# Splitting the experts' down weights during the first batch and parking both parts in memory

### What is the reference?

```python
mod = (silu(c) @ wmod).reshape(2, 6, 1, 512)
sa, ca, ga, sb, cb, gb = ...            # the gates ga, gb are floored at 0.25 in size
h = layernorm(x) * (1 + ca) + sa
q, k, v = elu(h @ Wq.T) + 1, elu(h @ Wk.T) + 1, h @ Wv.T      # 16 heads of 32
kv = sum_t k v ; z = 1 / (q . sum_t k + 1e-6)
x = x + ga * ((q kv z) @ Wo.T)
h = layernorm(x) * (1 + cb) + sb
combine = top-2 softmax of (h / |h|) @ router_w
x = x + gb * sum_e combine[:, e] * (h @ Wa[e] @ Wb[e])
```

### Which lines change?

The weights `wb` are loaded early, into the space of modulation weights that are used up. ScalarE splits off the high parts behind tiles 4 and 5 of the first batch, VectorE makes the low parts in four pieces in tiles 5, 6 and 7, and both parts are stored to memory as they are made. After the last q they are loaded to where the dense steps read them. ScalarE's split of the first m and GpSimd's clearing of `no_rows`, which lie in the same space, wait for the stores. The load of tile 10's x goes ahead of that of `wa_f`.

```diff
+    wb_raw = at("wb_raw", [P, E, C], F32, U_AT)
+    wb_lo_first = at("wb_lo_first", [P, E, C], F32R, U_AT)
+    wb_hi_first = at("wb_hi_first", [P, E, C], F32R, U_AT + E * ROW)
...
+    wb_kept = [nc.dram_tensor(f"wb_kept{n}", [P, E, C], F32, kind="Internal").ap() for n in range(2)]
...
@@ SyncE
             sp.dma_start(wa_raw[:], chunked(wa)).then_inc(wa_in, 16)
+            sp.wait_ge(mod_ready, 4)
+            sp.dma_start(wb_raw[:], wb.rearrange("e r c -> r e c")).then_inc(wb_in, 16)
             sp.dma_start(xq[:, TB:NT, :], x_t[:, TB:NT, :]).then_inc(x_in[3], 16)
+            for g in range(NB):
+                e = slice(g * EPB, (g + 1) * EPB)
+                sp.wait_ge(wb_hi_ready, g + 1)
+                sp.dma_start(wb_kept[0][:, e, :], f32(wb_hi_first[:, e, :])).then_inc(wb_kept_out, 16)
+                sp.wait_ge(wb_ready, 2 * g + 2)
+                sp.dma_start(wb_kept[1][:, e, :], f32(wb_lo_first[:, e, :])).then_inc(wb_kept_out, 16)
...
             sp.wait_ge(q_mm, NT)
-            sp.dma_start(wb_raw[:], wb.rearrange("e r c -> r e c")).then_inc(wb_in, 16)
+            sp.wait_ge(wb_kept_out, 16 * 2 * NB)
+            sp.dma_start(f32(wb_hi[:]), wb_kept[0]).then_inc(wb_hi_in, 16)
+            sp.dma_start(f32(wb_lo[:]), wb_kept[1]).then_inc(wb_lo_in, 16)
+            reload_x(TB + 2)
             sp.wait_ge(attn_mm, TG)
             sp.dma_start(wa_f[:], chunked(wa)).then_inc(wa_in, 16)
-            reload_x(TB + 2)
             reload_x(TB + 3)
@@ GpSimd, routing_constants
+                pool.wait_ge(wb_kept_out, 16 * 2 * NB)
                 nc.gpsimd.memset(no_rows[:], 0).then_inc(route_step, 1)
@@ ScalarE
+            def split_wb(g):
+                act.wait_ge(wb_in, 16)
+                act.wait_ge(mod_acc_ready, 4 * B)
+                e = slice(g * EPB, (g + 1) * EPB)
+                nc.scalar.activation(wb_hi_first[:, e, :], wb_raw[:, e, :], ACT.Copy).then_inc(wb_hi_ready, 1)
...
             with act.Fori(2, 5) as t:
                 tile(t, t, d=B * t)
+            split_wb(0)
             tile(GA + 1, GA + 1)
+            split_wb(1)
             for i in (TB - 2, TB - 1):
                 tile(i)
             sum_k_out(0)
             phi_parts_k(TB)
+            act.wait_ge(wb_kept_out, 16 * 2 * NB)
             split_m(0)
...
             split_hT(dense(TG + 1))
-            split_wb(0)
             split_sT(TG)
             copy_logits_T(TG + 1)
-            split_wb(1)
             split_qz(TG + 2)
@@ VectorE
+            def rest_of_wb(piece):
+                dve.wait_ge(wb_hi_ready, piece // 2 + 1)
+                here = slice(piece * EPB // 2, (piece + 1) * EPB // 2)
+                nc.vector.tensor_tensor(wb_lo_first[:, here, :], wb_raw[:, here, :], f32(wb_hi_first[:, here, :]),
+                                        ALU.subtract).then_inc(wb_ready, 1)
...
             def tile(i, b, d=None, row=None, gates=(), wo=None, pieces=()):
                 next_norm(i + 1, b)
                 phi_k(i)
...
                 if wo is not None:
                     gate_wo(wo)
+                for piece in pieces:
+                    rest_of_wb(piece)
                 rest_of_hT(i + 1)
                 phi_q(i)
...
-            tile(TB - 3, 0, gates=(0,))
-            tile(TB - 2, 0, gates=(1,))
+            tile(TB - 3, 0, gates=(0,), pieces=(0,))
+            tile(TB - 2, 0, gates=(1,), pieces=(1,))
...
-            tile(TB - 1, 1, wo=0)
+            tile(TB - 1, 1, wo=0, pieces=(2, 3))
             mask_kv(0)
...
-            norm_2(TG + 2, (lambda: rest_of_wb(0),))
-            rest_of_wb(1)
+            norm_2(TG + 2)
             rest_of_hT(dense(TG + 2))
@@ TensorE, first_experts_down
-                pe.wait_ge(wb_hi_ready, 2)
+                pe.wait_ge(wb_hi_in, 16)
...
-                    if e % (EPB // 2) == 0:
-                        pe.wait_ge(wb_ready, 2 * e // EPB + 1)
+                    if e == 0:
+                        pe.wait_ge(wb_lo_in, 16)
                     last = mm(ffn_ps[:], sT_hi[:, e, :], wb_lo[:, e, :], start=False, stop=(e == E - 1))
```

More of the change, by code:

```diff
@@ L81, in adaln_block @@
     wb_lo = at("wb_lo", [P, E, C], F32R, WQKV_AT + E * ROW)
-    wb_raw = at("wb_raw", [P, E, C], F32, WQKV_AT + E * ROW)
     META = 4
@@ L323, in adaln_block @@
         wb_hi_ready, wb_ready = sem("wb_hi_ready"), sem("wb_ready")
+        wb_kept_out, wb_hi_in, wb_lo_in = sem("wb_kept_out"), sem("wb_hi_in"), sem("wb_lo_in")
         logit_T_mm, logits_T_ready = sem("logit_T_mm"), sem("logits_T_ready")
@@ L826, in copy_logits_T @@
                 nc.scalar.activation(logits_T[:], misc_ps[0:2 * E, 0:P], ACT.Copy).then_inc(logits_T_ready, 1)
[L828 to L832, removed]
             def split_sT(n):
@@ L1077, in floor_gate_row, with tile @@
                 floor_gate(g, n, e)
-            def tile(i, b, d=None, row=None, gates=(), wo=None):
+            def tile(i, b, d=None, row=None, gates=(), wo=None, pieces=()):
                 next_norm(i + 1, b)
@@ L1333, in rest_of_s @@
                 last.then_inc(sT_lo_ready, 1)
[L1335 to L1341, removed]
             def gate_ffn(n):
```

### What did one profiled run look like?

How to read it: one execution, slowest core, us unless ns; L and a number is a source line. 1 busy time by engine, 2 the same in 40 slices (tenths; PEclk the granted TensorE clock), 3 DMA queues, 4 the chain that set the end, 5 groups by cost and what they waited for, 6 DMA issues and landing times.

```text
span 434.4 us, 6883 instructions
## 1 busy us (share of the span) xinstructions
PE 406.6 (94%) x2131; PEld 326.1 (75%) x2131; DVE 340.6 (78%) x738; ACT 161.5 (37%) x338; POOL 185.8 (43%) x225
## 2 busy tenths in 40 slices
PE   5999999899999999999998898979999999999996
PEld 2578777787778888888766676767887887877876
DVE  6778878878598999999999988887637637637796
ACT  1836555334323432332343251134443443442101
POOL 0044443433554654674660423172374374462211
PEclk9999999999999999999999899999999999999999
DMA  7999200000131032211222930035145145142934
GB/s 275 387 388 394 105 0 0 0 2 0 33 129 48 26 48 27 34 42 24 50 45 49 372 42 5 24 75 147 42 154 150 49 151 171 28 137 78 365 139 146
DMA packets 26225, 47.60 MB, mean 110 GB/s; under 512 B 6541, under 2 KB 6925, under 8 KB 26192
## 3 DMA queue, kind: packets, MB, share of 16 engines
q1 hardware_dynamic: 20848, 34.82, 25.4%
q0 software_dynamic: 4192, 10.26, 8.1%
q10 hardware_dynamic: 1152, 2.10, 1.3%
HBM read 36.51 MB, written 12.50 MB: 113 GB/s over the span
## 4 chain that ended last, share of the span: by engine, by line
PE 44%; DVE 28%; issue 11%; ACT 7%; POOL 5%; DMA 4%; ACTq 0%; SPq 0%; POOLq 0%; DVEq 0%
PE bank L1512 13%; PE bank L1682 4%; PE bank L1750 3%; DMA x_blk<-h_rows,meta_blk 3%; PE bank L1723 3%; PE bank L1724 2%; DVE bn L1006 2%; DVE den L1135 2%; ACT hT_hi L710 2%; DVE h L1025 2%; DVE q_ksum L1133 2%; PE bank L1673 2%; DVE xq L1154 2%; PE bank L1759 2%; PE bank L1760 2%
## 5 line engine op out<-in xcount | busy, mean ns | idle before, releaser
L1512 PE MATMUL bank<-w_hi,hT_hi 128*128 128x512 f32 x192 | 56.4, 415 | 0.0
L1512 PE MATMUL bank<-w_lo,hT_hi 128*128 128x512 f32 x192 | 51.8, 391 | 0.1
L1512 PE MATMUL bank<-w_hi,hT_lo 128*128 128x512 f32 x192 | 51.7, 391 | 0.0
L524 POOL TENSOR_SCALAR var_eps<-mean_var 128x1 f32<-128x1 f32 x24 | 14.9, 619 | 80.8 <-DVE mean_var L1009 80.2
L1512 PEld LDWEIGHTS bank<-w_lo,hT_hi 128*128 128x128 f32 x192 | 36.0, 188 | 8.6 <-DVE w_lo L1034 0.5
L1512 PEld LDWEIGHTS bank<-w_hi,hT_lo 128*128 128x128 f32 x192 | 36.0, 188 | 8.2 <-DVE hT_lo L1030 0.3
L622 POOL DMA_INDIRECT parts<-y_blk,meta_blk x23 | 23.8, 1035 | 40.5 <-DVE y_blk L1257 36.8
L1512 PEld LDWEIGHTS bank<-w_hi,hT_hi 128*128 128x128 f32 x192 | 33.4, 189 | 6.1 <-issue 1.4
L545 POOL TENSOR_TENSOR k_acc<-k_acc,k_sb 128x512 f32<-128x512 f32 x14 | 24.3, 1738 | 24.0 <-DVE k_sb L1060 24.0
L1025 DVE SCALAR_TENSOR_TENSOR h<-h,rstd,mods 128x512 f32<-128x512 f32 x24 | 24.6, 1023 | 9.8 <-POOL rstd L526 9.4
L614 POOL DMA_INDIRECT x_blk<-h_rows,meta_blk x23 | 23.8, 1033 | 15.0 <-DMA meta_blk<-slots 9.5
(11 more groups left out here) (225 smaller groups left out, 1004.6 us busy)
## 6 DMA issues: line engine op xcount, KB each, us to landing
xq<-x SPq DMA_DIRECT2D x18, 256.0 KB, 4.1
wmod_raw<-wmod SPq DMA_DIRECT2D x4, 1024.0 KB, 15.0
part<-parts SPq DMA_DIRECT2D x16, 256.0 KB, 5.4
out<-xq SPq DMA_DIRECT2D x15, 256.0 KB, 2.6
wmod_raw<-wmod SPq DMA_DIRECT2D x4, 512.0 KB, 5.3
wo_f<-wo SPq DMA_DIRECT2D x2, 1024.0 KB, 11.0
wa_raw<-wa SPq DMA_DIRECT2D x1, 2048.0 KB, 17.0
xq<-x SPq DMA_DIRECT2D x1, 2048.0 KB, 19.6
```

Of the source, the lines that this page charges most:

```text
L1512: last = mm(dst, part[:, cols(k)], w_of(k), start=(part is hi and w_of is w_hi_of and k == 0), stop=(part is passes[2][0] and w_of is pass ...
```

### How fast was the old version?

| | |
|---|---|
| time, median of 3 runs | 436.83 us |
| the profiled execution | 436.27 us, span 434.4 us |
| busy PE / VectorE (DVE) / ScalarE (ACT) / GpSimd (POOL) | 406.6 / 340.6 / 161.5 / 185.8 us |
| chain that ended last, by engine | PE 44%, DVE 28%, issue 11%, ACT 7%, POOL 5%, DMA 4% |
| sum of k on GpSimd (L545) | 14 operations, mean 1738 ns |
| load of wb, 2048 KB | issued at 236.6 us, landed after 10.0 us |
| stores of out, 256 KB | 2.6 us from issue to landing |
| DMA moved | 47.60 MB |

### What did the forecast say?

VectorE was taken to set the pace where work is removed, with a tight order where it is added. 436.8 us plus 2.7 lost minus 1.7 gained gave 437.8 us, range 435.8 to 439.0.

### What happened to the run time?

About level: a run takes 0.26% more time than it did.

The changed kernel takes 437.62 us (median of 12 executions, 435.79 to 438.54), the kernel before 436.51 us beside it: a ratio of 1.0026, 95% interval 1.0014 to 1.0037. It is slower by about 1.1 us.

What follows compares the result with a forecast made beforehand.

Steps and rivals of the forecast that it cites:

- The loss: End of the first batch, where VectorE gets 4.7 us of added work: 2.7 us lost, handed on by the second batch.
- The pieces in tiles 5 and 6: First two low-part pieces, in tiles where VectorE has short waits on ScalarE: a shift of 0.7 us out of 2.4.
- VectorE's waiting behind the output weights: 1.53 us free on VectorE after gating the output weights, but already used by GpSimd's sum of k.
- the collision with the sum of k: Behind the output weights' gating, last two pieces and GpSimd's sum of k want the same time: about 1.2 us more.
- The gain: Dense steps without the low-part work: VectorE's chain of gate, q's normalisation and transposition moves up about 1.7 us.
- The rival of 435.8 us: Sum of k slips between pieces, costing only 1.4 us; dense steps gain TensorE's full 2.4 us; faster given 0.20.
- The stores and loads: Stores should land before VectorE reaches m; loads of both parts have some 20 us before use in the dense steps.

### Why the sum came out right and two of its terms did not

**The main cause.** The change moves 4.7 us of VectorE work, the low parts of the down weights, from one stretch where VectorE sets the pace to another where it also does, and the exchange about balances. The dense steps gain 2.0 us: from tile 10's normalised q to tile 11's, 17.15 us instead of 19.15, in all five traces of kernels that make no low parts there. The end of the first batch loses 1.55 us up to the low part of m (the batch's matrix of kv times the gated output weights), in all four traces with VectorE's early pieces; with these pieces alone left out, m is back at its old time and the kernel takes 435.77 us, against 437.45 of the changed kernel on the same chip. The remaining 0.45 us is handed back in the blocks behind: from tile 11's normalised q to the end of the span the changed kernel takes 159.95 us at full clock, the kernel before 159.48 (two traces; in two more with the clock kept full, as told next, 160.52 and 159.67). With 16 unused matmuls that keep TensorE busy in its two long waits, and with them the clock full, the spans of the two kernels average 433.83 and 433.73 us; the four and six executions that had a full clock by themselves average 433.93 and 433.90. Inside the span, at full clock, the change is therefore worth nothing that these runs can tell from zero.

**What makes it slower than nothing** are two smaller things that no part of the sum named. One is shown: the device time is 0.35 us longer beyond the span (2.12 against 1.77 us with the waits filled, 2.18 against 1.81 without), and no execution of the one kernel reaches into the range of the other (2.09 to 2.27 and 1.71 to 1.90 us). What causes it was not tried. The other, TensorE's granted clock, is only indicated. Seven of 22 executions of the changed kernel had a mean clock of 0.992 or less, four of 29 of the kernel before, and with the 16 unused matmuls in the two waits the difference in the mean device times came down from 0.78 us (437.37 against 436.59) to 0.47 us (435.96 against 435.49). But the counts are small, the two differences have intervals of 0.4 and 0.3 us to either side, and the two pairs ran on different chips. About 0.1 of the 0.78 us stays unassigned; the second trace of the changed kernel waited 1.2 us for a gather that landed late, the one trace of the kernel that splits the weights early and once more in the dense steps 1.27 us, and how often that happens in each kernel was not counted.

**Predicted: slower by 1.0 us, 437.8 us. Measured: 437.62 us.** The way was right that the work goes from one VectorE-bound stretch to another and that the new place costs. That the sum came out to 0.2 us is luck: 2.7 lost and 1.7 gained were forecast, 1.55 and 2.0 were measured, so its two places by themselves make the kernel 0.45 us faster. What fills the gap is the 0.45 us in the blocks, the time outside the span and, it seems, the clock, none of which the forecast had.

**The loss, forecast 2.7 us, was 1.55 us.** Two terms of it were too large. The pieces in tiles 5 and 6 were put at 0.7 us; the next tile's normalised rows came 0.18 us later (97.62 against 97.44). There VectorE's waits for ScalarE swallowed them almost whole. The second is how much of VectorE's waiting behind the output weights was free. The forecast counted the collision with the sum of k in full, and it came: the gating held GpSimd up, the sum of k (3.26 us) slipped in behind it, and the last two pieces took 3.44 us where two take 2.46 alone. But behind them VectorE had not only its wait of 1.53 us for the row copies to use up, it had a further 0.29 us for the q parts. Counted from start to start of its operations, 1.60 and 0.38 us of the pieces' 3.36 us went into these two waits, and 1.38 us came through, with the 0.18 us before them. Only work added to a stretch minus all waits in it, down to the operation that the next engine waits for, counts.

The Trainium skill ("SBUF — State Buffer", section "Who interferes with whom") says that a VectorE instruction with two inputs in SBUF and a GpSimd instruction that reads SBUF exclude each other, and that the one issued first keeps the other out until it is done. The rows agree: 3.26 us for a sum of k beside a gating of 2.29 us, where the shortest sum takes 1.27 us, and a piece of 2.30 us instead of 1.23 behind it.

**The gain, forecast 1.7 us, was 2.0 us.** The chain was the right one: the low part of tile 10's rows starts 1.0 us earlier although the changed kernel comes to this point 0.7 us later (its attention sum 264.27 against 263.54), and the gate and q's normalisation follow at once. The forecast read the start of that low part as the measure, which gives 1.76 us, and missed 0.24 us in the operations behind it.

**The rival of 435.8 us** had the sum of k slip in between the pieces, the loss come down to 1.4 us and TensorE gain its full 2.4 us in the dense steps. Its loss is almost the measured number, but not for its reason: the sum of k did cost VectorE its 1.0 us (3.44 against 2.46), and it was VectorE's waits that took up more than was forecast. Its 2.4 us of gain was not there, because VectorE's chain through q, not the matmuls, set the next step: TensorE waits 0.80 us for tile 11's normalised q where it waited 0.38.

**The stores and loads** were rightly put off the path. The last store landed by 108.4 us, VectorE came to m at 112.0 us; both parts of the weights landed 7.9 and 12.8 us after 238 us and were read from 264 us on.

**The clock.** The changed kernel was traced twice. In the second trace the granted clock from 290 to 294 us is 0.57, its matmuls there run at the lower of the two levels, 1.2 GHz instead of 2.4, and TensorE had waited 2.69 us before; in the first trace it had waited 2.68 us and kept 1.00. The same wait costs 1.3 us in one execution and nothing in another, so no term of a sum over one trace can hold it. The Trainium skill ("TensorE: Matmul & The Clock Gate", section "What's actually happening") says that the array's clock has these two levels and that the gate does not keep step with the kernel, so that the same kernel meets it differently from run to run; the two traces agree.

### What carries over to other kernels?

Before work is moved out of a stretch that an engine bounds, look whether the place it goes to is bound by the same engine: waits of that engine in the new stretch are the only room, and here 4.7 us of work found some 4.1 us of them (by the starts of the operations), of which a neighbour on GpSimd used 1.1. Count the room to the operation that another engine waits for, and count GpSimd's work beside VectorE's two-input operations as VectorE's own. Where a kernel differs by a few tenths of a per cent, take two traces, and compare device time less span and the mean granted clock over many executions before the order of the work is blamed.

### What did the runs show that was not expected?

- The time outside the span is not a constant: 1.81 us in the kernel before, 1.81 with nothing but the loads of ready parts put in, 1.93 in the changed kernel without VectorE's early pieces, 2.18 in the changed kernel, 2.62 with the weights split early and a second time in the dense steps. What sets it was not tried; the 16 matmuls added to TensorE did not move it (1.77 us).
- In all traces with ScalarE's early splits its second copy of the first blocks' up weights begins about 0.3 us later ("issue", with nothing that the profile shows), and the first blocks take 0.26 us longer at full clock; in the three without them it does not. Why was not tried.
- The two kernels in which VectorE makes no low parts of these weights at all had the lower clock most often: 16 of their 23 executions had a mean clock of 0.992 or less, against 4 of 29 of the kernel before and 7 of 22 of the changed kernel. One of them, with nothing but the loads of ready parts put in, has a span 2.1 us shorter than the kernel before among executions of like mean clock (0.995 or 0.996), but a median time only 1.2 us lower. Why the clock falls more often there was not tried.
- Ten unused matmuls (2.56 us) in a wait of 2.4 to 2.7 us cost nothing that the trace shows beyond the wait, kept the clock at 1.00, and with six more in an earlier wait of 1.4 us took the mean span of the kernel before from 434.21 to 433.73 us.
